# Four scan groups ahead of the routed experts instead of three, with the scatters spread over two of them and twelve mixture additions moved to VectorE

## The chip, the cores and the metric

The kernel runs on one core of a Trainium2 chip. The metric is the device time of one execution in microseconds (us); lower is better. TensorE is called PE here (PEld is its weight load), VectorE DVE, ScalarE ACT, GpSimd POOL, and SP is the engine that issues most DMAs.

## What is computed

The reference is two transformer-like layers over 4096 rows of 256 numbers. Layer 0 (chunked linear attention plus a dense mixture of 16 small experts) is not touched by the change. Layer 1 is:

```python
xn = _layernorm(x)
# scan branch: 4 recurrences per row, of which each row mixes 2
g, v, d = (einsum('bsd,mde->mbse', xn, W) + b for W, b in ((Wg, bg), (Wv, bv), (Wd, bd)))
h = _linear_scan(sigmoid(g) * tanh(v), 0.001 + 0.998 * sigmoid(d))   # h_t = a_t h_{t-1} + x_t
scan = einsum('bsm,mbsd->bsd', comb, h)                              # comb: softmax over the top 2 of 4
# routed branch: each row goes to one of 8 experts
top_idx = argmax(xn @ gate_w.T + gate_b + expert_bias)
ffn = relu(xn @ w1[e] + b1[e]) @ w2[e] + b2[e]                       # e = top_idx of the row
out = x + scan + ffn
```

## The kernel before

The 4096 rows are cut into 8 **groups** of 512. Block A computes layer 0, group by group. Block RBC computes layer 1 in three stages, and each engine has its own program, written out in order:

1. **Scan groups ahead of the slots** (`for g in range(B_FIRST)`, `B_FIRST = 3`: groups 0, 1 and 2, unrolled).
2. **23 slots** of the routed branch (`every_slot`): up to 256 rows of one expert each, taken from `xs_d`, written to `y_d`.
3. **The scan groups that remain** (`Fori(B_FIRST, GROUPS)`), a loop of 33.86 us per group.

A scan group has 8 **steps** `(g, i)`, one for each of 4 recurrences and 2 halves of the columns. In a step PE makes three products of 512 columns (`scan_products`, 18 matmuls); ACT applies the three functions and makes `a_b`; DVE makes `xs_b`, the scan `h_b`, and the product with the mixture weight (into `accO` for the first two steps, into `hw_b` for the other six); in those six steps POOL adds `hw_b` to `accO` (`mix`; the last two go to `accT`). PE turns `accT` of group g-1 into rows (`to_rows`, 8 transposes, which wait for the last of those additions) after the step `rows_step(g)` of group g, and DVE takes the rows up one step later (`total`). PE may be two steps ahead of ACT, since a step has three of six PSUM banks; ACT's step waits for `xs_b` of two steps before; `hw_b` and `h_b` have two buffers each, so DVE's product of step i waits for the addition of step i-2, and the first product of a group waits for all additions of the group before.

Between these lies the routing. After step (1, 0) DVE computes in `slot_rows` where each row goes (`pos_i`, semaphore `r_pos`) and which expert each slot has (`slot_e`, `r_slot`). POOL then writes the 4096 normalised rows into `xs_d` by 32 indirect DMAs, 4 for each group of rows: `scatter`, at the eight steps that `SCATTER_AT` lists, each in POOL's queue ahead of that step's addition. SP loads the rows for them (`load_xn1`, four buffers, so loads 4 to 7 wait for scatters 0 to 3), loads the first expert's weights after `r_slot`, and loads the first slot's rows after all scatters have landed (`all_scattered`). In the last group ahead of the slots PE transposes these rows (`rows_T`) after step 6; DVE splits the weights (`w1_half`) after steps 5 and 6 and the rows (`rows_lo`) after step 6. The first slot on PE waits for `rows_lo`.

After the slots POOL gathers each row's expert result from `y_d`: for group 2, then for groups 0 and 1, whose scan results wait in `first_res`; then for each group of the loop at its step 5 (`gather_rows`). DVE adds the gathered rows of groups 0 and 1 to `first_res` in the last group's steps 5 and 6.

Of the kernel before, what the change touches and what calls it, by code (L numbers as in the profile page):

```python
# [56 lines left out]
N_STAGE = 4  # L57
B_FIRST = 3
KB = 1024


def build(nc, a, out):
# [106 lines left out]
    y_b = rb("y_b", [P, JT, D], F32)  # L169
    first_res = rb("first_res", [P, 2, JT, D], F32)  # L170
    accT = rb("accT", [P, DC, GT], F32)
# [26 lines left out]
    w2_l = rc("w2_l", [P, FJ, D], F32R)  # L198
    first_y = Region(at_raw)("first_y", [P, 2, JT, D], F32)
    xn1_r = Region(at_w2)("xn1_r", [P, XN_RING, JT, D], F32)  # L200
# [323 lines left out]
    def zero(g):  # L524
        return isinstance(g, int) and g == 0
# [561 lines left out]
    def rows_step(g):  # L1087

        return {1: 4, 2: 3}.get(g, 2) if isinstance(g, int) else 2

# [24 lines left out]
    with nc.Block("RBC") as block:  # L1115

        @block.sync
        def _(sp):
# [18 lines left out]
            def body(g, last=False):  # L1137
                if not last:
                    load_x1T(g + 1)
                    load_comb(g + 1)  # L1140
                if not zero(g):
                    wait_alone(sp, fin_ok, g)
                    if not (isinstance(g, int) and g <= B_FIRST - 1):
                        sp.dma_start(out_v[bass.ds(g - 1, 1)].rearrange("a p j d -> p (a j) d"),
                                     x1_b[:]).then_inc(out_st, 16)
                        wait_alone(sp, out_st, 16 * (g - 2))
                sp.dma_start(x1_b[:], x1_d[bass.ds(g, 1)].rearrange("a p j d -> p (a j) d")).then_inc(x1b_in, 16)
# [33 lines left out]
            sp.wait_ge(comb_st, 32)  # L1181
            for g in range(XN_RING, GROUPS):
                load_xn1(g)

            def expert(n):
# [64 lines left out]
            load_rows(0, 0)  # L1250
            body(2)
            e = expert(1)
# [8 lines left out]
            body(GROUPS - 1, True)  # L1261
            for g in (0, 1):
                sp.wait_ge(first_ok, g + 1)
                sp.dma_start(out_v[g], first_res[:, g]).then_inc(first_st, 16)
# [4 lines left out]
            sp.wait_ge(first_st, 32)  # L1269
            sp.wait_ge(out_st, 16 * (GROUPS - 1))  # L1270

# [201 lines left out]
        def _(pool):  # L1473
# [31 lines left out]

            SCATTER_AT = [(1, 1), (1, 2), (1, 3), (1, 4), (1, 6), (1, 7), (2, 0), (2, 2)]

# [23 lines left out]
            def body(g):  # L1531
                if zero(g):
                    xs(0)
                for i in range(MC):
# [6 lines left out]
                    if i == GATHER_STEP and not isinstance(g, int):  # L1541
                        gather_rows(g)
                    if i >= DC:
                        mix(g, i)
# [6 lines left out]
            gather(y_b, pos_i[:, (B_FIRST - 1) * JT:B_FIRST * JT], y_in)  # L1551
            for g in (0, 1):
                gather(first_y[:, g], pos_i[:, g * JT:(g + 1) * JT], first_y_in)
# [4 lines left out]
        def _(dve):  # L1558
# [22 lines left out]

            def slot_rows():

                dve.wait_ge(r_cum, 1)
                cum = ps[:, 7, 0:256].rearrange("p (t e) -> p t e", e=E1)
                link(dve.tensor_copy(tot[:], ps[:, 7, 256:512].rearrange("p (t e) -> p e t", e=E1)))
# [3 lines left out]
                for half in (0, 1):  # L1590
# [18 lines left out]
                                              op0=ALU.mult, op1=ALU.subtract))  # L1609

                link(dve.tensor_tensor(incl[:], incl[:], tot[:], ALU.subtract))
                link(dve.tensor_tensor(incl[:], incl[:], pair0[:].unsqueeze(2).to_broadcast((P, E1, TILES)), ALU.add))
# [6 lines left out]
                link(dve.tensor_reduce(rmax[:], rt1[:], AX.X, ALU.add))  # L1619
                dve.tensor_copy(pos_i[:], rmax[:]).then_inc(r_pos, 1)  # L1620

                se = (P, N_ROUND * ROUND, E1)
# [13 lines left out]
            def step(g, i):  # L1636
# [19 lines left out]
                elif not zero(g):  # L1656
# [4 lines left out]
                                  comb_b[:, bass.ds(ring(g), 1), :, m, :].rearrange("p a t q -> p (a t) q"),  # L1661
                                  ALU.mult).then_inc(hw_ok, 1)

            def total(g):

                dve.wait_ge(x1b_in, 16 * (g + 1))
                if isinstance(g, int) and g < B_FIRST - 1:
                    dve.wait_ge(fin_full, g + 1)
                    dve.tensor_tensor(first_res[:, g], side4, x1_b[:], ALU.add).then_inc(fin_ok, 1)
                    return  # L1670
                dve.wait_ge(y_in, 64 * (g - 1))
                dve.tensor_tensor(x1_b[:], x1_b[:], y_b[:], ALU.add).then_inc(fin_sum, 1)
                dve.wait_ge(fin_sum, g - 1)
                dve.wait_ge(fin_full, g + 1)
# [71 lines left out]
            for g in range(1, B_FIRST):  # L1746
                for i in range(MC):
                    step(g, i)
                    if g == 1 and i == 0:
                        slot_rows()  # L1750
                    if i == rows_step(g) + 1:
# [16 lines left out]
            for i in range(MC):  # L1768
                step(g, i)
                if i == rows_step(g) + 1:  # L1770
                    total(g - 1)
                if i in (5, 6):
                    if i == 5:
                        dve.wait_ge(first_y_in, 2 * 64)
                    dve.tensor_tensor(first_res[:, i - 5], first_res[:, i - 5], first_y[:, i - 5],
                                      ALU.add).then_inc(first_ok, 1)
# [36 lines left out]
```

## Time and profile before

| | us |
|---|---|
| median of 3 runs | 1093.1 (1092.13 to 1093.76) |
| the profiled execution | 1092.9 |
| its span, first to last instruction | 1091.1 |
| PE busy | 1048.5 (96%) |
| DVE busy | 768.5 (70%) |
| ACT busy | 636.7 (58%) |
| POOL busy | 403.3 (37%) |

The span is 1.8 us shorter than the execution's time. Busy shares are averages over stages with different limits. Of PE the idle time counts, by place and by what ended it, together with the clock that was granted; of the other engines it counts who waits for them.

### The profile page before, as it was taken

The page shows a single profiled execution, that of the slowest core. Times are in us where ns is not written, and L with a number is a line of the kernel's source. Part 1 is how long each engine was busy: PE and PEld are TensorE (multiplying, and loading weights), DVE is VectorE, ACT ScalarE, POOL GpSimd, SP SyncE. Part 2 cuts the span into 40 slices and gives each one's busy share as a digit, 9 for nine tenths or more (in the row PEclk, how much of TensorE's full clock was granted, in tenths as well). Part 3 has the DMA queues.
Part 4 walks back from the last instruction along what each step waited for, and adds up shares of the span by engine and source line. Part 5 has one row for each costly group of instructions (what it writes and reads, how often), then busy time and mean ns, then how long its engine had stood idle before and what let it go on. Part 6 is the DMA issues. An engine that isn't in the chain of part 4 may idle for free. (4 is left out here: it accounts for less than half of the span.)

```text
span 1091.1 us, 20708 instructions
## 1 busy us (share of the span) xinstructions
PE 1048.5 (96%) x6692; PEld 938.3 (86%) x6692; DVE 768.5 (70%) x1263; ACT 636.7 (58%) x1152; POOL 403.3 (37%) x332
## 2 busy tenths in 40 slices
PE   6999999999999999999988978999999999999995
PEld 5898988989888898987866758999999998888884
DVE  5865657556565755667689668777777774888777
ACT  4554444444444444444554557888888984666663
POOL 3344443534444353443454871000000004553346
PEclk9999999999999999999999988999999999999998
DMA  5225011110101112012344556788777864422313
GB/s 175 69 79 182 27 38 58 39 58 0 58 38 38 58 38 96 0 42 95 128 161 163 188 208 206 249 251 257 246 258 242 264 204 142 139 96 83 109 38 116
DMA packets 72680, 134.70 MB, mean 123 GB/s; under 512 B 10048, under 2 KB 42688, under 8 KB 71616
## 3 DMA queue, kind: packets, MB, share of 16 engines
q1 hardware_dynamic: 63280, 120.65, 33.2%
q0 software_dynamic: 3072, 8.39, 2.3%
q10 hardware_dynamic: 6288, 5.16, 1.4%
q8 instruction: 21, 0.34, 0.1%
q14 instruction: 19, 0.16, 0.1%
HBM read 98.72 MB, written 35.45 MB: 123 GB/s over the span
## 5 line engine op out<-in xcount | busy, mean ns | idle before, releaser
L651 POOL TENSOR_TENSOR acc<-acc,ytmp 128x512 f32<-128x512 f32 x120 | 156.4, 1304 | 251.3 <-ACT ytmp L739 237.5
L1378 ACT ACTIVATE act_o<-ps,scan_bias 128x512 f32<-128x512 f32 x192 | 128.4, 687 | 112.2 <-PE ps L373 81.4
L803 DVE SCALAR_TENSOR_TENSOR hT_l<-ps,hT_h 128x512 fp32r<-128x512 f32 x128 | 87.7, 685 | 116.8 <-ACT hT_h L702 116.8
L739 ACT ACTIVATE ytmp<-ps,sel 128x256 f32<-128x256 f32 x256 | 107.4, 471 | 101.5 <-PE ps L950 100.9
L371 PE MATMUL ps<-x1T,WB_h 128*128 (+1 forms) x384 | 154.0, 401 | 4.9 <-POOL WB_l L522 2.7
L373 PE MATMUL ps<-x1T,WB_l 128*128 (+1 forms) x384 | 151.4, 394 | 0.0
L372 PE MATMUL ps<-x1T,WB_h 128*128 (+1 forms) x384 | 150.7, 392 | 0.0
L948 PE MATMUL ps<-vals_h,hT_h 128*128 128x256 f32 x512 | 145.3, 284 | 2.3 <-DVE hT_l L803 2.3
L949 PE MATMUL ps<-vals_l,hT_h 128*128 128x256 f32 x512 | 143.8, 281 | 0.0
L950 PE MATMUL ps<-vals_h,hT_l 128*128 128x256 f32 x512 | 143.7, 281 | 0.0
L702 ACT ACTIVATE hT_h<-ps 128x512 fp32r<-128x512 f32 x128 | 76.4, 597 | 99.9 <-PE ps L373 99.8
L1648 DVE TENSOR_TENSOR_SCAN h_b<-a_b,hstate,xs_b 128x512 f32<-128x512 f32 x64 | 94.2, 1472 | 28.4 <-ACT a_b L1383 21.1
L371 PE MATMUL ps<-sT_h,w_h 128*128 128x256 f32 (+1 forms) x368 | 103.6, 281 | 5.0 <-issue 5.0
L371 PE MATMUL ps<-xT_h,keys_h 128*128 128x512 f32 x256 | 105.4, 412 | 0.8 <-DVE xT_l L412 0.8
L948 PEld LDWEIGHTS ps<-vals_h,hT_h 128*128 128x128 f32 x512 | 96.6, 189 | 11.0 <-DVE hT_l L803 3.3
L839 DVE SCALAR_TENSOR_TENSOR acc<-ps,sel,acc 128x256 f32<-128x256 f32 x240 | 103.9, 474 | 3.0 <-PE ps L950 2.9
L372 PE MATMUL ps<-sT_l,w_h 128*128 128x256 f32 (+1 forms) x368 | 103.8, 282 | 0.0
L373 PE MATMUL ps<-sT_h,w_l 128*128 128x256 f32 (+1 forms) x368 | 103.7, 282 | 0.0
L372 PE MATMUL ps<-xT_l,keys_h 128*128 128x512 f32 x256 | 101.4, 396 | 0.0
L373 PE MATMUL ps<-xT_h,keys_l 128*128 128x512 f32 x256 | 101.4, 396 | 0.0
L949 PEld LDWEIGHTS ps<-vals_l,hT_h 128*128 128x128 f32 x512 | 96.4, 188 | 4.4
L950 PEld LDWEIGHTS ps<-vals_h,hT_l 128*128 128x128 f32 x512 | 97.0, 189 | 0.0
(218 smaller groups left out, 2604.7 us busy)
## 6 DMA issues: line engine op xcount, KB each, us to landing
raw<-w SPq DMA_DIRECT2D x92, 512.0 KB, 5.1
x1T<-xT_d SPq DMA_DIRECT2D x16, 512.0 KB
comb_b<-comb_d SPq DMA_DIRECT2D x8, 1024.0 KB
xs_d<-zeros ACTq DMA_DIRECT2D x1, 4992.0 KB, 18.7
x_in<-x SPq DMA_DIRECT2D x8, 512.0 KB, 3.9
x_d<-x SPq DMA_DIRECT2D x8, 512.0 KB, 4.2
xn_d<-xn SPq DMA_DIRECT2D x8, 512.0 KB, 2.6
xT_d<-nT_h SPq DMA_DIRECT2D x8, 512.0 KB, 2.7
```

The source lines that it names most:

```text
L371: pe.matmul(dst, wh, xh, start=start, stop=False)
L372: pe.matmul(dst, wh, xl, start=False, stop=False)
L373: return pe.matmul(dst, wl, xh, start=False, stop=stop)
L651: pool.tensor_tensor(dst[:, 2:4, :], acc[:, 2:4, :], ytmp[:, k % 2, :, :], ALU.add).then_inc(acc23, 1)
L739: act.activation(ytmp[:, k % 2, j - 2, :], yb(k, j), ACT.Copy, scale=sel[:, j, k:k + 1]).then_inc(y_23, 1)
L803: dve.scalar_tensor_tensor(out=hT_l[:, k % 2, :], in0=ps[:, k % 2, :], scalar=0.0, in1=hT_h[:, k % 2, :].bitcast(F32), op0=ALU.max, op1=AL ...
L839: dve.scalar_tensor_tensor(out=dst[:, j, :], in0=yb(k, j), scalar=sel[:, j, k:k + 1], in1=acc[:, j, :], op0=ALU.mult, op1=ALU.add).then_in ...
L948: pe.matmul(yb(k, j), hT_h[:, k % 2, s], vals_h[:, k, :], start=True, stop=False)
L949: pe.matmul(yb(k, j), hT_h[:, k % 2, s], vals_l[:, k, :], start=False, stop=False)
L950: last_mm = pe.matmul(yb(k, j), hT_l[:, k % 2, s], vals_h[:, k, :], start=False, stop=True)
L1378: act.activation(act_o[:, i % 2, w, :], ps[:, 3 * (i % 2) + w, :], func, bias=scan_bias[:, w, i:i + 1]).then_inc(act_g, 1)
L1648: dve.tensor_tensor_scan(h_b[:, i % 2, :], a_b[:, i % 2, :], xs_b[:, i % 2, :], hstate[:, i:i + 1], ALU.mult, ALU.add).then_inc(scan_ok, 1)
```

## The change

- `B_FIRST` is 4: group 3 moves from the loop to the groups ahead of the slots. The work ahead of the slots that was tied to the last such group (`w1_half`, `rows_T`, `rows_lo`, the slot's first loads) moves with it, from group 2 to group 3.
- The eight scatters, in steps (1,1) to (2,2) before, stand at (1,3), (1,5), (1,7), (2,0), (2,1), (2,2), (2,4) and (2,6).
- The additions of groups 2 and 3 (`mixed_on_dve`) move from POOL to DVE, 6 in each; POOL issues none in these groups.
- `slot_rows` is cut in three: `count_blocks` after step (1,0), `row_positions` (which ends in `r_pos`) after (1,1), `expert_table` (which ends in `r_slot`) after (2,1).
- `rows_step(1)` is 5, not 4: the rows of group 0 are turned one step later.
- On SP, loads 4 to 6 of `load_xn1` come after `body(1)`, then `body(2)`, then load 7, then the expert's weights and the first slot's rows; `body(3)` comes where `body(2)` was.
- Three groups' results wait to the end instead of two: `first_res` has a third part, POOL gathers 4 more times between the slots and the loop, DVE adds a third part in the last group (steps 4, 5, 6), and three stores precede the last one.

```diff
-B_FIRST = 3
+B_FIRST = 4
...
-        return {1: 4, 2: 3}.get(g, 2) if isinstance(g, int) else 2
+        return {1: 5, 2: 3}.get(g, 2) if isinstance(g, int) else 2
+
+    def mixed_on_dve(g):
+
+        return isinstance(g, int) and 2 <= g < B_FIRST
...
             body(1)
             sp.wait_ge(comb_st, 32)
-            for g in range(XN_RING, GROUPS):
+            for g in range(XN_RING, GROUPS - 1):
                 load_xn1(g)
+            body(2)
+            load_xn1(GROUPS - 1)
...
             all_scattered(sp)
             load_rows(0, 0)
-            body(2)
+            body(3)
...
-            SCATTER_AT = [(1, 1), (1, 2), (1, 3), (1, 4), (1, 6), (1, 7), (2, 0), (2, 2)]
+            SCATTER_AT = [(1, 3), (1, 5), (1, 7), (2, 0), (2, 1), (2, 2), (2, 4), (2, 6)]
...
-                    if i >= DC:
+                    if i >= DC and not mixed_on_dve(g):
                         mix(g, i)
...
             gather(y_b, pos_i[:, (B_FIRST - 1) * JT:B_FIRST * JT], y_in)
-            for g in (0, 1):
+            for g in range(B_FIRST - 1):
                 gather(first_y[:, g], pos_i[:, g * JT:(g + 1) * JT], first_y_in)
...
+                if i >= DC and mixed_on_dve(g):
+                    if i >= MC - DC:
+                        dve.wait_ge(fin_full, g)
+                    dve.wait_ge(hw_ok, n + 1)
+                    mixed = accT if i >= MC - DC else accO
+                    dve.tensor_tensor(mixed[:, c, :], accO[:, c, :], hw_b[:, i % 2, :], ALU.add).then_inc(acc_ok, 1)
...
-                    if g == 1 and i == 0:
-                        slot_rows()
+                    if (g, i) == (1, 0):
+                        count_blocks()
+                    if (g, i) == (1, 1):
+                        row_positions()
+                    if (g, i) == (2, 1):
+                        expert_table()
...
-                if i in (5, 6):
-                    if i == 5:
-                        dve.wait_ge(first_y_in, 2 * 64)
-                    dve.tensor_tensor(first_res[:, i - 5], first_res[:, i - 5], first_y[:, i - 5],
+                if 4 <= i < 4 + B_FIRST - 1:
+                    if i == 4:
+                        dve.wait_ge(first_y_in, 64 * (B_FIRST - 1))
+                    dve.tensor_tensor(first_res[i - 4], first_res[i - 4], first_y[:, i - 4],
                                       ALU.add).then_inc(first_ok, 1)
```

## Rows read from the trace of the kernel before

**Rows 1.** The page, section 1: busy time, share, instructions

```profile
PE 1048.5 (96%) x6692; PEld 938.3 (86%) x6692; DVE 768.5 (70%) x1263; ACT 636.7 (58%) x1152; POOL 403.3 (37%) x332
```

**Rows 2.** Windows: stretch, length, busy time (instructions) by engine, granted clock, DMA

```profile
599.00:633.00 34.00, 28.00 (x124) 22.24 (x122) 19.79 (x27) 16.36 (x27) 28.87 (x25) 0.96 0.62 216
...
662.00:664.00 2.00, 2.00 (x11) 2.00 (x11) 2.00 (x2) 0.00 (x0) 1.85 (x1) 0.50 0.14 47
...
1014.00:1048.00 34.00, 34.00 (x154) 28.00 (x153) 27.32 (x35) 21.45 (x33) 15.89 (x11) 1.00 0.23 79
```

**Rows 3.** Timeline of PE: start, length, instruction, [idle before it]

```profile
594.63 1.03 PE L1284 MATMUL ps<-ident,accT 128*128 128x128 f32 x8
...
632.97 1.11 PE L1284 MATMUL ps<-ident,accT 128*128 128x128 f32 x4 [5.55 <-POOL accT L1502]
...
658.85 0.55 PE L371 MATMUL ps<-sT_h,w_h 128*128 128x256 f32 x1 [4.98 <-issue]
...
953.41 1.03 PE L1284 MATMUL ps<-ident,accT 128*128 128x128 f32 x8
...
987.27 1.04 PE L1284 MATMUL ps<-ident,accT 128*128 128x128 f32 x8
```

**Rows 4.** Timeline of DVE, same columns

```profile
580.90 0.42 DVE L1586 COPY tot<-ps 128x256 f32<-128x256 f32 x1
...
586.88 0.43 DVE L1611 TENSOR_TENSOR incl<-incl,tot 128x256 f32<-128x256 f32 x1
...
590.85 0.17 DVE L1624 TENSOR_SCALAR sblk<-sblk 128x8 f32<-128x8 f32 x1
...
594.31 0.68 DVE L1642 TENSOR_TENSOR xs_b<-act_o 128x512 f32<-128x512 f32 x1
...
636.40 0.68 DVE L1642 TENSOR_TENSOR xs_b<-act_o 128x512 f32<-128x512 f32 x1
...
639.16 0.68 DVE L1642 TENSOR_TENSOR xs_b<-act_o 128x512 f32<-128x512 f32 x1
...
647.82 1.21 DVE L1669 TENSOR_TENSOR first_res<-ps,x_b 128x1024 f32<-128x1024 f32 x1
...
656.92 1.22 DVE L1686 TENSOR_TENSOR w_l<-raw,w_h 128x1024 fp32r<-128x1024 f32 x1
658.06 0.68 DVE L1691 TENSOR_TENSOR sT_l<-ps,sT_h 128x512 fp32r<-128x512 f32 x1
...
1081.57 1.74 DVE L1659 TENSOR_TENSOR hw_b<-h_b,comb_b 128x512 f32<-128x512 f32 x1 [1.89 <-POOL accO L1502]
```

**Rows 5.** Waits of PE, 560 to 660: total us, times, longest

```profile
PE ps L371 <- ACT act_o L1378: 1.7, 2, 1.3
PE ps L1319 <- DVE first_res L1669: 1.1, 1, 1.1
```

**Rows 6.** Timeline of POOL, same columns

```profile
602.70 1.30 POOL L1502 TENSOR_TENSOR accO<-accO,hw_b 128x512 f32<-128x512 f32 x1
...
620.97 1.59 POOL L1515 DMA_INDIRECT xs_d<-xn_r,pos_i  x1 [0.30 <-issue]
...
629.39 0.96 POOL L1515 DMA_INDIRECT xs_d<-xn_r,pos_i  x1 [0.30 <-issue]
...
631.64 1.28 POOL L1502 TENSOR_TENSOR accT<-accO,hw_b 128x512 f32<-128x512 f32 x1
...
936.20 1.68 POOL L1502 TENSOR_TENSOR accO<-accO,hw_b 128x512 f32<-128x512 f32 x1 [3.19 <-DVE hw_b L1659]
```

**Rows 7.** Timeline of ACT, same columns

```profile
654.68 0.63 ACT L1383 ACTIVATE a_b<-act_o 128x512 f32<-128x512 f32 x1
```

**Rows 8.** DMA issues, 530 to 680: KB each, median us to landing

```profile
xn_r<-xn_d SPq DMA_DIRECT2D x8, 512.0 KB, 7.3
```

**Rows 9.** Timeline of PE in block A, same columns as rows 3

```profile
516.33 0.39 PE L948 MATMUL ps<-vals_h,hT_h 128*128 128x256 f32 x1 [1.90 <-DVE hT_l L803]
516.55 0.28 PE L949 MATMUL ps<-vals_l,hT_h 128*128 128x256 f32 x1
```

More of the change, by code:

```diff
@@ L169, in build @@
     y_b = rb("y_b", [P, JT, D], F32)
-    first_res = rb("first_res", [P, 2, JT, D], F32)
+    first_ab = Region(start_a)("first_ab", [P, 2, JT, D], F32)
+    first_c = rb("first_c", [P, JT, D], F32)
+    first_res = [first_ab[:, 0], first_ab[:, 1], first_c[:]]
     accT = rb("accT", [P, DC, GT], F32)
@@ L198, in build @@
     w2_l = rc("w2_l", [P, FJ, D], F32R)
-    first_y = Region(at_raw)("first_y", [P, 2, JT, D], F32)
+    first_y = Region(at_raw)("first_y", [P, B_FIRST - 1, JT, D], F32)
     xn1_r = Region(at_w2)("xn1_r", [P, XN_RING, JT, D], F32)
@@ L1145, in body @@
                                      x1_b[:]).then_inc(out_st, 16)
-                        wait_alone(sp, out_st, 16 * (g - 2))
+                        wait_alone(sp, out_st, 16 * (g - B_FIRST + 1))
                 sp.dma_start(x1_b[:], x1_d[bass.ds(g, 1)].rearrange("a p j d -> p (a j) d")).then_inc(x1b_in, 16)
@@ L1261, in _ @@
             body(GROUPS - 1, True)
-            for g in (0, 1):
+            for g in range(B_FIRST - 1):
                 sp.wait_ge(first_ok, g + 1)
-                sp.dma_start(out_v[g], first_res[:, g]).then_inc(first_st, 16)
+                sp.dma_start(out_v[g], first_res[g]).then_inc(first_st, 16)
             for half in (0, 1):
@@ L1268, in _ @@
                 sp.dma_start(out_v[GROUPS - 1][:, tiles, :], x1_b[:, tiles, :]).then_inc(out_st, 16)
-            sp.wait_ge(first_st, 32)
-            sp.wait_ge(out_st, 16 * (GROUPS - 1))
+            sp.wait_ge(first_st, 16 * (B_FIRST - 1))
+            sp.wait_ge(out_st, 16 * (GROUPS - B_FIRST + 2))
         @block.tensor
@@ L1551, in _ @@
             gather(y_b, pos_i[:, (B_FIRST - 1) * JT:B_FIRST * JT], y_in)
-            for g in (0, 1):
+            for g in range(B_FIRST - 1):
                 gather(first_y[:, g], pos_i[:, g * JT:(g + 1) * JT], first_y_in)
@@ L1580, in choose_expert, with count_blocks @@
                 dve.tensor_tensor(onehot[:], rt1[:], rmax[:].unsqueeze(2).to_broadcast(r), ALU.is_equal).then_inc(r_hot, 1)
-            def slot_rows():
+            def count_blocks():
                 dve.wait_ge(r_cum, 1)
-                cum = ps[:, 7, 0:256].rearrange("p (t e) -> p t e", e=E1)
                 link(dve.tensor_copy(tot[:], ps[:, 7, 256:512].rearrange("p (t e) -> p e t", e=E1)))
@@ L1609, in slot_rows, with row_positions @@
                                               op0=ALU.mult, op1=ALU.subtract))
+            def row_positions():
+                cum = ps[:, 7, 0:256].rearrange("p (t e) -> p t e", e=E1)
                 link(dve.tensor_tensor(incl[:], incl[:], tot[:], ALU.subtract))
@@ L1620, in slot_rows, with expert_table @@
                 dve.tensor_copy(pos_i[:], rmax[:]).then_inc(r_pos, 1)
+            def expert_table():
                 se = (P, N_ROUND * ROUND, E1)
@@ L1667, in total @@
                 if isinstance(g, int) and g < B_FIRST - 1:
+                    if zero(g):
+                        dve.wait_ge(wb_lo2, 3)
                     dve.wait_ge(fin_full, g + 1)
-                    dve.tensor_tensor(first_res[:, g], side4, x1_b[:], ALU.add).then_inc(fin_ok, 1)
+                    dve.tensor_tensor(first_res[g], side4, x1_b[:], ALU.add).then_inc(fin_ok, 1)
                     return
-                dve.wait_ge(y_in, 64 * (g - 1))
+                dve.wait_ge(y_in, 64 * (g - B_FIRST + 2))
                 dve.tensor_tensor(x1_b[:], x1_b[:], y_b[:], ALU.add).then_inc(fin_sum, 1)
-                dve.wait_ge(fin_sum, g - 1)
+                dve.wait_ge(fin_sum, g - B_FIRST + 2)
                 dve.wait_ge(fin_full, g + 1)
```

## The prediction

> **What bounds the kernel now.** I read the page first: PE is busy 96% of the span [rows 1], so a change off PE can give back only the stretches in which PE waits or runs at half clock. The windows by stage show where these lie [rows 2]. In the loop after the slots PE is busy 34.00 of 34.00 us at clock 1.00; a loop group takes 987.27 - 953.41 = 33.86 us of PE alone [rows 3], and a step (33.86 - 0.85) / 8 = 4.13 us (0.85 for the eight transposes: their 1.03 less an overlap with the next matmul, an estimate). From 599 to 633, ahead of the slots, PE is busy 28.00 of 34.00 at clock 0.96, while POOL, with its scatters, is busy 28.87 [rows 2]. PE's waits there are: 5.55 us in `to_rows(1)`, which waits for POOL's last `accT` of group 1, then half clock for some matmuls; 4.98 us before the first slot, which the view calls "issue" but which is the wait for `rows_lo`, since that ends at 658.74 and PE goes on at 658.85 [rows 3, 4]; 1.7 us for ACT, which stands behind DVE's `slot_rows`; 1.1 us for DVE's rows [rows 5]. The first slot begins at half clock (0.50 at 662 to 664 [rows 2]). So the stage is paced by the chain POOL (scatter, addition), then DVE, then PE.
>
> **The change, part by part.** I write S for the start of the first slot on PE, 658.85 us before [rows 3]. The change adds one group ahead of S and takes one from the loop. The new time is the old one, plus the growth of S, minus 33.86, plus what the slots, the loop and the tail lose or gain.
>
> *Routing on DVE.* `count_blocks` costs 586.88 - 580.90 = 5.98 us, `row_positions` 590.85 - 586.88 = 3.97, `expert_table` 594.31 - 590.85 = 3.46; a DVE step without additions 639.16 - 636.40 = 2.76 [rows 4]. Nothing ahead of 580.90 changes. So step (1,1) begins at 586.88 instead of 594.31, `pos_i` is there one step (2.76) later than before, at 593.6, and step (1,2) is done at 580.90 + 5.98 + 2.76 + 3.97 + 2.76 = 596.4. The `xs_b` on which ACT waited for (1,3) comes 7.4 us earlier, which ends the 1.7 us that PE waited for ACT. PE, at 594.63 then done with step (1,4) [rows 3], goes on at once with (1,5), and turns group 0's rows behind that.
>
> *POOL in group 1.* Before, from 602.70 to 631.64 + 1.28 = 632.92, it did 6 additions of 1.30 and 4 scatters, so a scatter costs (30.22 - 7.8) / 4 = 5.6 us (1.4 for each of its 4 instructions) [rows 6]. Now group 1 has three scatters: from 596.4 on, 6 x 1.30 + 3 x 5.6 = 24.6, so the last `accT` is done at 621.0, not 632.92. PE comes to `to_rows(1)` after seven more steps and one set of transposes: 594.63 + 7 x 4.13 + 0.85 = 624.4. The 5.55 us wait and its half clock fall away, with 3.4 us to spare. Behind the scatters stand only additions; DVE's product (1,5) waits for addition 3 behind the first scatter, and (1,7) for addition 5, done before 613.5, and PE needs neither for two steps more. DVE's first product of group 2 does wait for all six: DVE stands still until 621.0, and ACT and PE pass it, being two steps ahead.
>
> *The five scatters beside group 2.* They lie on a POOL that has no additions, so nobody waits behind them until the last has landed.
>
> *DVE from 621.0.* An added `tensor_tensor` costs 0.68 and, since it waits for the product before it, no overlap: 0.77 in all, an estimate, and so a step with it 3.53: less than PE's 4.13. The queue is then product (2,0) 0.6; (2,1) 2.76; `expert_table` 3.46; six steps of 3.53 = 21.2; `total(1)` 1.2 [rows 4]; (3,0) and (3,1) 5.5; (3,2) to (3,4) 10.6; `total(2)` 1.2: 46.5 us, to 667.6. PE, from 594.63 with 17 steps and three sets of transposes, ends (3,5) at 667.4. ACT's `a_b` is ready 1.44 us behind PE's step (654.68 + 0.63 [rows 7], against the end of PE's last step before the slots, 658.85 - 4.98 = 653.87 [rows 3]), at 668.8, so DVE has nearly caught up. Step (3,5), counted from 668.1, 3.53; `w1_half` 1.14; (3,6) 3.53; `w1_half` 1.14; `rows_lo` 0.68 [rows 4]; 0.1 to PE: **S = 678.2**. PE ends its own groups at 594.63 + 19 x 4.13 + 3 x 0.85 + 0.4 = 676.1, so it still waits 2.1 us there instead of 4.98. Of the twelve additions only the last two, which stand in front of `rows_lo`, cost time here, 1.5 us; the others are hidden under PE's steps.
>
> *SP's queue.* x1T for group 3 now stands behind load 6, which waits for scatter 2. That is issued by 619.7; taking for the landing, and for each load behind it, the 7.3 us of such a load [rows 8], it is there by 635, against 641.8, when PE starts group 3. Load 7 stands behind `total(1)`, 639.7 on DVE: 7.3 + a scatter of 5.6 + 7.3 to land + 7.3 for the first slot's rows gives 667.2, against PE's `rows_T` at 671.5. Both are hidden, with 4 to 7 us of cover; late, they would hold PE one for one.
>
> *After the slots.* Four more gathers, 4 x 1.4 = 5.6 us on POOL ahead of the additions. POOL waited 3.19 us for DVE before the third addition of that group [rows 6], and DVE has 1.3 us a step to spare against PE; a delay of 2.4 us that is left dies out on PE's two steps of lead. I take 0; 2.4 at most. The third `first_res` addition (1.14) in the last group lies ahead of a 1.89 us wait of DVE for POOL [rows 4]: 0, at most 0.5 if it slows POOL's copy. Its store is issued while that wait lasts, ahead of the last group's.
>
> *The first slot's clock.* After a wait of 4.98 it ran at half clock, to 664 or so: 5.2 us for 2.6 us of work. After 1.90 us of idling in block A the next matmuls ran at full clock (0.28 [rows 9]); 2.1 is near that, but the slot's other engines may not let PE use it all: I book 0 and keep -2.6 as the lower end.
>
> **The sum.** 678.2 - 658.85 - 33.86 = -14.5. Against the profiled execution, 1092.9: **1078.4 us**. That execution is 0.2 below the median of the runs, which I leave as it is.
>
> One rule speaks against the change. Scatter instructions took between 0.96 us, with DVE idle, and 1.59 us with DVE working [rows 6]. The Trainium skill, page "SBUF — State Buffer", summary for kernel authors, advises not to hide DMAs issued by GpSimd under VectorE work, because their descriptors wait while VectorE is in its fast modes; its section on who interferes with whom exempts two-input additions. The trace shows a lengthening and no halt; what it would come to here, 1084.3, is the second rival below.
>
> **The rivals.**
> 1. *The sum holds*: 1074.5 to 1081.5.
> 2. *Scatters are stretched by DVE.* In group 1 DVE is less often held up than before. With all 12 instructions at 1.59 + 0.30 instead of 1.4, `accT` is 12 x 0.49 = 5.9 us late, DVE's queue with it, one for one: S 684.1, 1084.3. For it: the 1.59 row. Against it: my 5.6 already holds such instructions, since DVE ran beside half of them.
> 3. *The waits only move.* If the scatters, pressed into fewer gaps, still end behind PE's `to_rows(1)`, and `rows_lo` still comes 5 us late, only the 1.7 us for ACT is won: 1092.9 - 1.7 = 1091.2. It needs `accT` at 630, three scatters of 8.6 us each; no row is near.
> 4. *Slower: DVE becomes the bound of group 2.* Beside POOL's additions a DVE operation of 0.68 took 1.74 [rows 4]. If the five scatters beside group 2 did the same to its 20 tensor operations (8 steps' `xs_b` and products, six additions, less what lies ahead of 621.0), DVE's queue grows by 20 x 1.06 = 21.2 and S with it: 1099.6. It turns the sign from 0.73 us an operation on. Against it: the DVE step that I took, 636.40 to 639.16, ran beside a scatter, undisturbed.
>
> **How the numbers follow.** Chances: the sum 0.71, stretched scatters 0.18, moved waits 0.06, slower 0.05. The range of 1074.5 to 1084.5 takes in the first two: below, the -2.6 of the clock and the 1.5 of the additions, if DVE has caught up by then (4.1, cut to 3.9); above, rival 2, which also covers the 2.4 and 0.5 behind the slots. About 0.2% (2.2 us) is what a measurement of this kernel can tell from no change; rivals 1 and 2 are faster by more, 0.89; 3 is the same, 0.06; 4 is slower, 0.05.
>
> **What would show it.** Right: in the profile of after, PE has no wait for `accT` until the last group, one wait of about 2 us before the first slot, S at 678 and a loop period of 33.86; POOL's last `accT` of group 1 ends at 621; DVE operations in groups 2 and 3 stay at 0.68 and 1.28. Wrong: PE waits for x1T at group 3 or for the slot's rows (SP's queue), scatter instructions beyond 1.6 us, DVE operations of 1.7 us in group 2, or a first loop group longer than 33.9.

## The result and the profile after

| | before | after |
|---|---|---|
| time, us (median; lowest to highest of four) | 1093.29 (1092.13 to 1093.76) | 1085.62 (1085.28 to 1086.01) |
| the profiled execution, us | 1092.9 | 1085.92 |
| its span, us | 1091.1 | 1084.1 |

The ratio is 0.993, with a 95% interval of 0.9918 to 0.9941: 7.7 us faster. The forecast was 14.5 us faster, 1078.4, with 1074.5 to 1084.5 as its range; the time lies 1.1 us above the upper end. The sign came out, and so did the mechanism ahead of the slots; of the size about half did.

The page of the kernel after, section 1 (busy time, share, instructions; before in [rows 1]):

```profile
PE 1046.7 (97%) x6692; PEld 936.3 (86%) x6692; DVE 774.4 (71%) x1275; ACT 637.4 (59%) x1152; POOL 384.8 (35%) x319
```

Windows of the kernel after (stretch, length, busy time by engine, granted clock, DMA share, GB/s; before in [rows 2]):

```profile
601.00:627.00 26.00, 26.00 (x120) 21.35 (x119) 18.80 (x26) 15.02 (x23) 22.70 (x18) 1.00 0.36 124
655.00:680.00 25.00, 23.81 (x111) 19.32 (x109) 23.88 (x35) 17.77 (x27) 2.41 (x2) 1.00 0.47 163
680.00:685.00 5.00, 2.86 (x24) 2.89 (x25) 4.77 (x8) 2.15 (x3) 0.00 (x0) 1.00 0.41 123
944.00:957.00 13.00, 10.40 (x47) 8.21 (x45) 6.59 (x9) 4.06 (x8) 10.39 (x10) 0.99 0.38 116
1014.00:1048.00 34.00, 34.00 (x157) 28.02 (x155) 27.39 (x35) 21.46 (x33) 15.89 (x11) 1.00 0.14 46
```

In group 1 PE is now busy throughout (26.00 of 26.00); the 5.55 us wait of [rows 3] is gone. But there is a new hole, 944 to 957, in the first group of the loop, where PE is busy 10.40 of 13.00. The timeline of PE says where (start, length, instruction, [idle before it]):

```profile
601.37 0.82 PE L1292 MATMUL ps<-ident,accT 128*128 128x128 f32 x6
...
627.00 1.04 PE L1292 MATMUL ps<-ident,accT 128*128 128x128 f32 x8
...
682.14 0.36 PE L373 MATMUL ps<-sT_h,w_h 128*128 128x256 f32 x1 [3.33 <-issue]
...
940.90 1.03 PE L1292 MATMUL ps<-ident,accT 128*128 128x128 f32 x8
...
956.91 0.79 PE L373 MATMUL ps<-x1T,WB_h 128*128 x1 [2.60 <-ACT act_o L1386]
...
979.50 0.71 PE L1292 MATMUL ps<-ident,accT 128*128 128x128 f32 x5
...
1013.35 0.82 PE L1292 MATMUL ps<-ident,accT 128*128 128x128 f32 x6
...
1074.60 1.09 PE L1292 MATMUL ps<-ident,accT 128*128 128x128 f32 x4 [5.74 <-POOL accT L1510]
1078.64 1.12 PE L1292 MATMUL ps<-ident,accT 128*128 128x128 f32 x4 [2.96 <-POOL accT L1510]
```

L1292 is `to_rows` (x5 and x6 where the view's window ended before the eighth transpose). From the start of one to the next, the first loop group takes 979.50 - 940.90 = 38.60 us, the next 1013.35 - 979.50 = 33.85, as in [rows 3]. PE's wait there is for ACT, and the timeline of ACT in that group shows it late (same columns):

```profile
943.36 0.69 ACT L1386 ACTIVATE act_o<-ps,scan_bias 128x512 f32<-128x512 f32 x1 [0.85 <-PE ps L375]
945.58 0.69 ACT L1386 ACTIVATE act_o<-ps,scan_bias 128x512 f32<-128x512 f32 x1 [1.52 <-PE ps L375]
948.42 0.69 ACT L1386 ACTIVATE act_o<-ps,scan_bias 128x512 f32<-128x512 f32 x1 [2.16 <-PE ps L375]
...
951.99 0.69 ACT L1386 ACTIVATE act_o<-ps,scan_bias 128x512 f32<-128x512 f32 x1 [2.16 <-PE ps L375]
955.59 0.69 ACT L1386 ACTIVATE act_o<-ps,scan_bias 128x512 f32<-128x512 f32 x1 [2.91 <-PE ps L375]
```

An activation should follow the last one by a third of a step, 1.38 us, that is after 0.69 us of idling; here they follow by 2.2 to 3.6. The view names PE's product as what ended the idling. PE had made these products long before: from its transposes at 940.90 to its stop at 954.31 lie some nine products of 1.38 us (an estimate from these rows). The second and the fifth of them end, at 944.70 and 948.82, with these matmuls:

```profile
944.31 0.39 PE L375 MATMUL ps<-x1T,WB_l 128*128 x1
...
948.43 0.39 PE L375 MATMUL ps<-x1T,WB_l 128*128 x1
```

What came late is the signal. By the trace's own times of semaphore updates, `b_full`, by which PE tells ACT of a product, was raised for these two at 945.55 and 955.57, and for the next four, which had ended at 950.19 to 954.32, in one burst from 955.65 to 955.87. Each late activation starts 0.02 to 0.03 us behind its signal, so ACT was ready and waited for PE's signals, which came up to 6.75 us behind the products. Where the texts below say that ACT is held, it is held by this. PE in turn stopped at 954.31 because ACT had not emptied the banks that it needed next. POOL's sixteen gathers run from 931.93 to 954.04, and ACT's last long gap ends at 955.59.

POOL in group 1 and DVE's start into group 2 (same columns; L1523 is a scatter, L1510 an addition):

```profile
598.79 1.67 POOL L1510 TENSOR_TENSOR accO<-accO,hw_b 128x512 f32<-128x512 f32 x1 [17.43 <-DVE hw_b L1672]
...
606.57 2.85 POOL L1510 TENSOR_TENSOR accO<-accO,hw_b 128x512 f32<-128x512 f32 x2
...
615.33 1.61 POOL L1510 TENSOR_TENSOR accO<-accO,hw_b 128x512 f32<-128x512 f32 x1
...
618.35 1.25 POOL L1523 DMA_INDIRECT xs_d<-xn_r,pos_i  x1 [0.16 <-issue]
...
624.07 1.31 POOL L1510 TENSOR_TENSOR accT<-accO,hw_b 128x512 f32<-128x512 f32 x1
```

```profile
583.16 0.42 DVE L1593 COPY tot<-ps 128x256 f32<-128x256 f32 x1
...
625.48 0.69 DVE L1672 TENSOR_TENSOR accO<-h_b,comb_b 128x512 f32<-128x512 f32 x1 [4.58 <-POOL accT L1510]
```

The last `accT` of group 1 ends at 625.38, and DVE has waited 4.58 us for it.

**The balance.** In the profiled pair the span fell by 7.0 us. By the terms of the sum:

| term | forecast | trace | difference |
|---|---|---|---|
| start of `count_blocks` on DVE (580.90 before) | 0 | 583.16 | +2.26 |
| from there to the last `accT` of group 1 | 40.1 | 42.2 | +2.1 |
| from there to the first slot, S | 57.2 | 56.8 | -0.4 |
| S to the first `to_rows` of the loop (260.71 before) | 0 | 258.76 | -1.95 |
| first loop group (33.85 before) | 0 | 38.60 | +4.75 |
| last group and end (27.9 + 8.2 before) | 0 | 27.4 + 9.5 | +0.76 |

-14.5 + 2.26 + 2.1 - 0.4 - 1.95 + 4.75 + 0.76 = -7.0.

### The profile page after: what moved, and what is told of

It reads as the page before. It is cut to its first block and busy times, and to the rows that moved or that the text cites. A ratio compares the mean times of both kernels' runs of the same rounds, so it can differ in the third digit from the quotient of the medians.

```text
span 1084.1 us, 20593 instructions
## 1 busy us (share of the span) xinstructions
PE 1046.7 (97%) x6692; PEld 936.3 (86%) x6692; DVE 774.4 (71%) x1275; ACT 637.4 (59%) x1152; POOL 384.8 (35%) x319
## 5 line engine op out<-in xcount | busy, mean ns | idle before, releaser
L373 PE MATMUL ps<-x1T,WB_h 128*128 128x512 f32 (+1 forms) x384 | 154.9, 403 | 6.0 <-POOL WB_l L524 3.0
L375 PE MATMUL ps<-x1T,WB_l 128*128 128x512 f32 (+1 forms) x384 | 151.9, 396 | 0.0
L374 PE MATMUL ps<-x1T,WB_h 128*128 128x512 f32 (+1 forms) x384 | 151.3, 394 | 0.0
L1661 DVE TENSOR_TENSOR_SCAN h_b<-a_b,hstate,xs_b 128x512 f32<-128x512 f32 x64 | 98.4, 1537 | 27.1 <-ACT a_b L1391 17.2
L1530 POOL DMA_INDIRECT y_b<-y_d,pos_i x4 | 5.4, 1342 | 275.1 <-DMA y_d<-y_sb 274.2
```

The costliest lines, as they stand in the source:

```text
L373: pe.matmul(dst, wh, xh, start=start, stop=False)
L374: pe.matmul(dst, wh, xl, start=False, stop=False)
L375: return pe.matmul(dst, wl, xh, start=False, stop=stop)
L1661: dve.tensor_tensor_scan(h_b[:, i % 2, :], a_b[:, i % 2, :], xs_b[:, i % 2, :], hstate[:, i:i + 1], ALU.mult, ALU.add).then_inc(scan_ok, 1)
```

## The experiments

### The first loop group

**Gathers spread.** GpSimd's loop groups written out, the twelve gathers of `first_y` behind groups 4, 5 and 6:

```diff
-            for g in range(B_FIRST - 1):
-                gather(first_y[:, g], ...)
-            with pool.Fori(B_FIRST, GROUPS) as g:
+            for g in range(B_FIRST, GROUPS):
                 body(g)
+                n = g - B_FIRST
+                if n < B_FIRST - 1:
+                    gather(first_y[:, n], ...)
```

> The changed kernel; GpSimd's four loop groups are written out, the four gathers of y_b stay ahead of them, and the twelve of first_y go behind the loop groups 4, 5 and 6, four behind each. Theory A (the gathers ahead of the loop hold ScalarE in the first pass): first loop group 33.9 instead of 38.6 us, and 1085.6 - 4.7 = 1080.9 us. Rival B (something else in the changed kernel): first loop group 38.6 and 1085.6. Rival C (gathers hold ScalarE wherever they lie beside the scan): the 4.7 us come back as 1 to 2 us in each of groups 5, 6 and 7, and the time is 1084 to 1086.

Measured: 1079.75 us (1079.35 to 1081.20), ratio to before 0.9875 (0.9858 to 0.9891). The first loop group takes 973.40 - 939.55 = 33.85 us, PE's signals come 0.01 to 0.02 us behind the products, and ACT in it is regular:

```profile
942.01 0.69 ACT L1386 ACTIVATE act_o<-ps,scan_bias 128x512 f32<-128x512 f32 x1 [0.85 <-PE ps L375]
943.38 0.69 ACT L1386 ACTIVATE act_o<-ps,scan_bias 128x512 f32<-128x512 f32 x1 [0.69 <-PE ps L375]
944.76 0.69 ACT L1386 ACTIVATE act_o<-ps,scan_bias 128x512 f32<-128x512 f32 x1 [0.69 <-PE ps L375]
```

Theory A holds: without those gathers the group is whole, and the kernel is some 5 us faster than the changed one. Rival C falls: four gathers beside a later group cost nothing there.

**Four gathers more in the kernel before**, twice:

```diff
             for g in (0, 1):
                 gather(first_y[:, g], ...)
+            gather(first_y[:, 2], pos_i[:, 0:JT], more_in)
```

> The kernel before, with four gathers more between the twelve that it has and the loop (the rows of part 0 once more, into a third buffer that nothing reads). Theory A, ScalarE is held in the loop's first pass for as long as the gathers run: sixteen gathers hold it as in the changed kernel, the first loop group (start of one to_rows on TensorE to the next) grows from 33.85 to about 38.6 us, and the time from 1093.3 to about 1098. Rival B, the 4.75 us come from something else of the changed kernel (its fourth group written out, the additions on VectorE, another ring position): the first loop group stays at 33.9 and the time within 0.5 us of 1093.3.

> The kernel before with the four gathers more, once more, for a second trace: of its six executions five lay at 1096.5 to 1098.7 us and the traced one at 1093.2. Theory A: a trace of a long one shows the first loop group at 37 to 39 us, with ScalarE's idle stretches of 2 to 3 us in its first pass for as long as the gathers run, and TensorE waiting for act_o. Otherwise the added time stands elsewhere (the slots, or group 1) and theory A has no support from this kernel.

Measured: 1097.67 us, median of six, ratio 1.0038 (1.0024 to 1.0053); five of them at 1096.5 to 1098.7, and one, the traced one, at 1093.2. In that trace ACT is late by three activations (1.51, 2.14 and 1.45 us of idling), catches up, and PE never waits (34.05 us). The second time the traced execution took 1097.31, and the group takes 957.50 - 920.64 = 36.86 us. PE and ACT there:

```profile
936.78 0.50 PE L371 MATMUL ps<-x1T,WB_h 128*128 x1 [2.72 <-ACT act_o L1379]
```

```profile
925.44 0.69 ACT L1379 ACTIVATE act_o<-ps,scan_bias 128x512 f32<-128x512 f32 x1 [1.65 <-PE ps L373]
928.29 0.69 ACT L1379 ACTIVATE act_o<-ps,scan_bias 128x512 f32<-128x512 f32 x1 [2.16 <-PE ps L373]
...
933.97 0.69 ACT L1379 ACTIVATE act_o<-ps,scan_bias 128x512 f32<-128x512 f32 x1 [4.26 <-PE ps L373]
```

So the fourth group, the additions on DVE and the ring positions have no part in it: four gathers more do it in the kernel before, in most executions. And the kernel before had it already. With its twelve gathers, ACT's timeline of before reads:

```profile
924.26 0.69 ACT L1378 ACTIVATE act_o<-ps,scan_bias 128x512 f32<-128x512 f32 x1 [1.54 <-PE ps L373]
927.11 0.69 ACT L1378 ACTIVATE act_o<-ps,scan_bias 128x512 f32<-128x512 f32 x1 [2.17 <-PE ps L373]
```

PE's signals for these two came at 924.23 and 927.08, for products that had ended at 923.36 and 924.73. ACT lost some 2.3 us there and made it up again inside PE's two steps of lead. The step from twelve to sixteen used up that lead.

**The twelve beside group 5**, twice: as the spread gathers, but all twelve behind group 4.

> The changed kernel; GpSimd's loop group 4 is written out, and all twelve gathers of first_y stand behind it, so that they run beside group 5, the second pass of the other engines' loops. Theory A1 (what is held is the first pass of the loop alone): groups 4 and 5 at 33.9 us each, ScalarE's idle stretches in group 5 no longer than in group 6, and about 1081 us. Rival C (a stream of gathers holds ScalarE in any pass): group 5 takes 37 to 39 us and the time is 1085 or so. In between: the twelve run for about 15 us and put off two additions of group 5 on GpSimd by about 4 us, which could cost up to 2 us by itself; VectorE would then be seen to wait for accO, and not ScalarE late.

> The kernel with the twelve gathers behind group 4 once more, beside the run with new code, for a second trace: 1080.4 us, groups 4 and 5 at 33.85 us; ScalarE's idle stretches in group 5 at 0.7 to 0.9 us but for one of 1.5.

Measured: 1080.44 and 1080.53 us; groups 4 and 5 at 33.85 us in both; one idle stretch of ACT of 1.5 us in each. The long hold is one of group 4, not of twelve gathers anywhere.

**ACT's group 4 written out**, then DVE's too, with the sixteen gathers where the change has them:

```diff
-            with act.Fori(B_FIRST, GROUPS) as g:
+            for i in range(MC):
+                step(B_FIRST, i)
+            with act.Fori(B_FIRST + 1, GROUPS) as g:
```

> The changed kernel, sixteen gathers ahead of the loop as in it; on ScalarE alone group 4 is written out, so that its loop is entered with group 5, when the gathers are over. Theory F (what the gathers hold is the first pass of a loop's code): ScalarE's idle stretches in group 4 stay at 0.7 to 0.9 us, the first loop group takes 33.9 instead of 38.6 us, and the time is 1081 us, or somewhat more as far as VectorE, still in the first pass of its own loop, is held too (its idle stretches of 1.5 us there). Rival G (the gathers hold ScalarE in group 4, loop or not): idle stretches of 2 to 3 us, 38 us and 1085.6 us as before.

> As the run before it, with group 4 written out on VectorE as well. Theory F: no idle stretch of ScalarE or VectorE over 0.9 us (0.2 us) without a late partner in group 4, first loop group 33.9 us and about 1081 us. Rival G: 38 us and 1085.6 us. If ScalarE's copy alone is already 1081, this one adds nothing and is the same.

Measured: 1080.34 (1080.09 to 1082.41) and 1081.41 us (1079.48 to 1082.83). The group takes 33.85 and 34.65 us (one trace each). But ACT is not free: 1.52 us twice in the first trace, 1.52 and 3.64 in the second, where PE waits 0.53 us for it. Writing the group out shortens the hold by enough to hide it; it does not take it away. Neither F nor G holds as it was put.

**Sixty-four bytes a row.** On top of the spread gathers, twelve dummy ones in the old place that fetch 64 bytes of a row, not 1 KB.

> The kernel with the gathers of first_y spread over the loop groups (1079.75 us), and ahead of its loop twelve gathers more in their old place, with the same lists of rows but 64 bytes of each row instead of 1 KB, into a buffer that nothing reads: a sixteenth of the bytes, as many instructions on GpSimd and as many rows. Theory M (the bytes and the time on the DMA engines hold ScalarE in the first pass): no hold, first loop group 33.6 to 33.9 and 1079.7 us, up to 1 us more as GpSimd's first additions are put off. Rival N (the gather instructions or the number of rows do it): idle stretches of 2 to 3 us on ScalarE in group 4, first loop group 37 to 38.6 us, and 1083 to 1084.5.

Measured: 1085.09 us (1081.96 to 1086.13). The group takes 974.64 - 937.99 = 36.65 us, and ACT idles as above:

```profile
942.65 0.69 ACT L1389 ACTIVATE act_o<-ps,scan_bias 128x512 f32<-128x512 f32 x1 [1.51 <-PE ps L377]
945.49 0.69 ACT L1389 ACTIVATE act_o<-ps,scan_bias 128x512 f32<-128x512 f32 x1 [2.16 <-PE ps L377]
...
951.15 0.69 ACT L1389 ACTIVATE act_o<-ps,scan_bias 128x512 f32<-128x512 f32 x1 [4.25 <-PE ps L377]
```

Theory M falls: with a sixteenth of the bytes the hold is there as before (38.60 us in the changed kernel, 36.86 in the kernel before with sixteen gathers). Whether it is the gather instructions or the rows that they fetch was not told apart.

**New code in group 5; sixteen gathers in group 5.** The first writes ACT's groups 4 and 5 out one after the other, with the twelve gathers beside group 5. The second puts sixteen there in one stream, with the additions of group 5 on DVE so that GpSimd's lateness plays no part, and with the loops of both written out.

> The kernel with the twelve gathers of first_y behind group 4, beside group 5 (1080.4 us, group 5 at 33.9 us, ScalarE's longest idle stretch there 1.5 us, once); here ScalarE's groups 4 and 5 are written out one after the other, so that group 5 is code that it runs for the first time. Theory R (gathers hold ScalarE in code that it has not run yet): idle stretches of 1.5 to 3.6 us, several in a row, beside the twelve gathers in group 5, group 5 up to 2 us longer in some executions, 1080.4 to 1082.5 us. Rival T (it is the place, the start of the scan after the slots, and not the code): group 5 as in the kernel with the loop, no row of idle stretches over 0.9 us but the one, and 1080.4 us.

> The kernel with the gathers of first_y behind group 4, beside group 5, with four more behind them (part 0 once more, into a buffer that nothing reads but the wait for it): sixteen in one stream. So that GpSimd's additions are not late by the stream itself, VectorE makes those of group 5, and its loop groups are written out. Theory W (the length of the stream: from about the tenth gather on ScalarE is held, wherever it lies): idle stretches of 1.5 to 3.6 us on ScalarE over the last six gathers, group 5 at 35 to 39 us, 1082 to 1085 us. Rival T (the place behind the slots): ScalarE's idle stretches in group 5 at 0.7 to 1 us with one of 1.5 at most, group 5 at 33.9 us and 1080 to 1081 us.

Measured: 1080.44 and 1080.94 us. With new code one idle stretch of 1.44 us, as without. With sixteen gathers, from 969.03 to 994.29, none at all, up to the last of them; some of its rows:

```profile
984.81 0.69 ACT L1387 ACTIVATE act_o<-ps,scan_bias 128x512 f32<-128x512 f32 x1 [0.69 <-issue]
986.18 0.69 ACT L1387 ACTIVATE act_o<-ps,scan_bias 128x512 f32<-128x512 f32 x1 [0.69 <-PE ps L375]
988.93 0.69 ACT L1387 ACTIVATE act_o<-ps,scan_bias 128x512 f32<-128x512 f32 x1 [0.69 <-issue]
```

R and W fall. That leaves rival T, the place behind the slots; but the place is not all of it either. The same pattern stands in group 2, ahead of the slots, beside the scatters, in four of the kernels below: the three with the third scatter moved and the one with all additions on GpSimd. ACT in the first of them (`e11_seventh_free`):

```profile
631.11 0.69 ACT L1386 ACTIVATE act_o<-ps,scan_bias 128x512 f32<-128x512 f32 x1 [1.30 <-PE ps L375]
633.98 0.69 ACT L1386 ACTIVATE act_o<-ps,scan_bias 128x512 f32<-128x512 f32 x1 [2.18 <-PE ps L375]
```

PE's signals for these came at 631.09 and 633.96, for products that had ended at 630.30 and 631.67. The two places have in common that PE runs their code for the first time: group 2 is written out, and the first group behind the slots is the first pass of PE's loop, of which group 5 is the second. No run changed PE's loop, so this rival is untested. It cannot be all of it, since in group 2 of the changed kernel, beside the scatters too, no signal that the trace has comes more than 0.15 us late.

### The first slot

**The changed kernel once more.**

> The changed kernel once more, for a second trace. If the 2.3 us by which its first trace lay behind the kernel before ahead of group 1 are a matter of the execution: first to_rows at 596 to 597.5 us instead of 601.4, first slot S at 679.3 to 680.5 instead of 682.1, a wait of about 4.4 us in front of it, the slots 1.9 us longer (half clock at their start), first loop group 37.7 to 38.6, and a time within 1 us of 1085.6. If they belong to the change: to_rows at 601 again and S at 682.

Measured: 1084.31 us (1080.18 to 1085.53). The execution of 1080.18, near the time of the spread gathers, has no trace that could show whether the hold was missing in it. In the second trace, of an execution of 1085.53 us, DVE begins `count_blocks` at 582.09 and the first loop group takes 38.45 us. Over all traces in which neither these groups nor the scatters were touched it begins at 579.4 to 583.2, from there to the last `accT` of group 1 it is 42.2 us each time, and from that to S 56.8. By the terms set for this run it lies in between (first `to_rows` at 598.27, S at 681.09); but over all these traces the start of `count_blocks` scatters on both sides of the 580.90 of before, while the 42.2 us recur. So the +2.26 belongs to the execution and the +2.1 to the change. The wait before the first slot is 2.6 to 4.4 us in these traces.

**Group 3's additions back on GpSimd**, then all of them:

```diff
     def mixed_on_dve(g):
-        return isinstance(g, int) and 2 <= g < B_FIRST
+        return isinstance(g, int) and g == 2
```

> The changed kernel, with the additions of group 3 back on GpSimd, which has no scatters left by then; only those of group 2 stay on VectorE. Theory D (VectorE's chain from the last addition of group 1 to the first slot sets the start S, 682.1, and group 3's six additions are 0.68 us each in it): the chain is 4 us shorter, TensorE's wait of 3.3 us ahead of the first slot goes, S is 678.8 to 679.5; the first slot then gets no full clock from that wait, which gives back up to 2 us: 1082.5 to 1085 us. Rival E (the additions on GpSimd slow the VectorE operations beside them from 0.68 to 1.7 us, as in group 1, six or more times 1 us): S 683 to 685 and 1086.5 to 1088.5 us.

> The changed kernel with no addition on VectorE: those of groups 2 and 3 stand on GpSimd, in group 2 between the scatters. Theory H (moving them was needed): a scatter of 5.6 to 6.4 us stands in front of most additions of group 2, VectorE's next product waits for them as in the kernel before, its chain from the last addition of group 1 to the first slot grows from 56.8 to 62 to 68 us, and the time is 1088 to 1094. Rival K (VectorE is the bound of groups 2 and 3, and 12 additions of 0.69 us less in its chain gain more than the waits cost): 1081 to 1085.

Measured: 1083.73 us (1083.44 to 1084.34) and 1089.67 (1086.38 to 1089.91). With group 3's additions on GpSimd the chain from `accT` to S is 56.1 us instead of 56.8: it loses five additions of 0.69 ahead of `sT_l`, and the DVE operations beside GpSimd's additions grow:

```profile
662.00 2.14 DVE L1661 TENSOR_TENSOR_SCAN h_b<-a_b,hstate,xs_b 128x512 f32<-128x512 f32 x1
...
669.71 2.15 DVE L1661 TENSOR_TENSOR_SCAN h_b<-a_b,hstate,xs_b 128x512 f32<-128x512 f32 x1
...
673.70 1.79 DVE L1655 TENSOR_TENSOR xs_b<-act_o 128x512 f32<-128x512 f32 x1
```

1.28 became 2.14 twice, and 0.68 became 1.79 once. The Trainium skill, page "SBUF — State Buffer", summary for kernel authors, says that a VectorE instruction with two inputs in SBUF and a GpSimd one that reads SBUF exclude each other; these rows agree. Neither D nor E: in S it is nearly a draw, and the 1 to 2 us of the medians are not resolved further here. With all the additions on GpSimd, between the scatters, the chain is 61.5 us and PE waits for the `accT` of group 2 as well:

```profile
659.21 0.63 PE L1292 MATMUL ps<-ident,accT 128*128 128x128 f32 x4 [3.53 <-POOL accT L1510]
...
685.34 0.36 PE L373 MATMUL ps<-sT_h,w_h 128*128 128x256 f32 x1 [1.69 <-ACT act_o L1386]
```

H holds, at its low end: moving the additions was worth 4 to 5 us.

**The third scatter behind the last addition of group 1.**

```diff
-            SCATTER_AT = [(1, 3), (1, 5), (1, 7), (2, 0), (2, 1), (2, 2), (2, 4), (2, 6)]
+            SCATTER_AT = [(1, 3), (1, 5), (2, 0), (2, 1), (2, 2), (2, 3), (2, 4), (2, 6)]
```

> The changed kernel with the third scatter not ahead of the last addition of group 1 but behind it (step (2, 0), and the following ones one step on). Theory P (that scatter of 5.7 us, behind which the addition waits although its product is there 5 us earlier, starts VectorE's chain of 56.8 us late): accT of step (1, 7) ends 37 us after the count of blocks begins instead of 42.2, the first slot S goes from 98.9 to 94.5 us behind that count, where TensorE's own end takes over and its wait of 3.3 to 4.4 us is gone, and with it the half clock behind that wait (up to 2.2 us): 1085 - 4.4 = 1080.6, down to 1078.5 us. Rival Q (the scatters end later and the rows come late, or ScalarE becomes the bound of groups 2 and 3): S moves by less than 1.5 us and the time is 1083.5 to 1085.

Measured: 1084.78 us (1082.16 to 1084.98). The addition now ends at 620.39, 37.3 us behind the start of the count:

```profile
618.80 1.59 POOL L1510 TENSOR_TENSOR accT<-accO,hw_b 128x512 f32<-128x512 f32 x1 [0.72 <-DVE hw_b L1672]
620.55 1.72 POOL L1523 DMA_INDIRECT xs_d<-xn_r,pos_i  x1 [0.16 <-issue]
```

But S comes 97.4 us behind the count instead of 98.9: of 4.9 us, 1.5 arrive. The chain from `accT` is 60.1 us now, with DVE waiting for ACT's `a_b` three times (0.68, 1.40 and 0.23 us). Rival Q, in its second form: ACT, which follows PE's products, is what comes late next.

**All together, and without the earlier `sT_l`.** Spread gathers, each part added by DVE in its own group (5, 6, 7) instead of all in the last, and the third scatter moved; in the first version DVE also makes `sT_l` of the first slot one step earlier.

> Three edits on the changed kernel at once: the gathers of first_y spread over the loop groups and their additions made where each part has come (VectorE's loop written out, one addition in each of the groups 5, 6 and 7), the third scatter behind the last addition of group 1, and sT_l of the first slot made one step earlier on VectorE. By the runs so far: 1079.75 for the gathers spread; S 4.4 us earlier and full clock at the first slot by theory P, 2 to 6 us; the end of the last group 0.5 to 1.5 us earlier as two additions leave it: 1073 to 1077 us. If theory P is wrong: 1078 to 1079.5.

> The combined version (1078.9 us) without the earlier sT_l: gathers and their additions spread over the loop groups, third scatter behind the last addition of group 1. Theory U (the earlier first slot only met ScalarE's and VectorE's unfinished work of group 3, so that the slots took 262.8 instead of 260.4 us): the first slot 97.4 us behind the count of blocks, the slots 260 us or less, both together 357 us instead of 357.9, and 1077.9 us. Rival V (the slots' length belongs to the execution): 1079.5 us, 1 us more than the combined version.

Measured: 1078.86 us (1077.96 to 1080.27), ratio 0.9862 (0.9846 to 0.9879), and without the earlier `sT_l` 1077.35 (1075.69 to 1079.05), ratio 0.9853 (0.9832 to 0.9875). PE without it:

```profile
678.93 0.36 PE L373 MATMUL ps<-sT_h,w_h 128*128 128x256 f32 x1 [2.14 <-issue]
...
937.70 1.03 PE L1292 MATMUL ps<-ident,accT 128*128 128x128 f32 x8
...
971.55 1.04 PE L1292 MATMUL ps<-ident,accT 128*128 128x128 f32 x8
...
1064.98 1.09 PE L1292 MATMUL ps<-ident,accT 128*128 128x128 f32 x4 [4.07 <-POOL accT L1510]
1069.02 1.12 PE L1292 MATMUL ps<-ident,accT 128*128 128x128 f32 x4 [2.96 <-POOL accT L1510]
```

With the earlier `sT_l` the first slot starts at once, 95.1 us behind the count, but the slots then take 262.8 us, with waits of 0.96 and 1.07 us for DVE and of 1.60 us for the second block's rows; without it S is 97.4 behind and the slots take 258.8. Together 357.9 against 356.2: the traces speak for theory U; the two medians agree with it, but the single times overlap. The wait for `accT` in the last group is 4.07 us instead of 5.74, which is the gain of DVE's two additions less there. This version is faster than both kernels.

## Why the prediction missed

**What held.** The mechanism: one group ahead of the slots hides what stood uncovered there. PE does not wait at `to_rows(1)` any more; the loop period taken off was 33.86; the DVE operations in groups 2 and 3 stay at 0.68 and 1.28 us; DVE's chain from the last `accT` of group 1 to S was forecast at 57.2 us and is 56.8; SP's queue holds nobody. "Waits only move" and "DVE becomes the bound of group 2" did not happen. The rule of the Trainium skill that was set against the change (page "SBUF — State Buffer", summary for kernel authors) did not bite either: the three scatters of group 1 took 5.9, 5.7 and 5.7 us against 5.6, one of their instructions 1.94 us, and those beside group 2 up to 1.61 us an instruction with nobody waiting.

**The step that failed: "After the slots. Four more gathers ... I take 0; 2.4 at most."** It cost 4.75 us in the one trace and 4.6 in the other. The step asked what four gathers do to their own queue, to POOL's additions and to DVE behind them, and that part was right: POOL's third addition still waited 3.45 us for DVE. It never asked about PE's signals to ACT, which share no queue with them, and none of the four rivals did; only the last sign of being wrong, "a first loop group longer than 33.9", covered it. Yet the trace of before showed ACT late by 1.54 and 2.17 us beside the last of its gathers, at 924.26 and 927.11; I had not read ACT's timeline in the loop. The prediction leaned on "PE's two steps of lead" to swallow the delay, without seeing that twelve gathers already drew on it. With the gathers spread, the kernel came to 1079.75, inside the range and 1.4 above the forecast.

**A term mis-sized: POOL in group 1.** Forecast 6 x 1.30 + 3 x 5.6 = 24.6 us, measured 625.38 - 598.79 = 26.6. The six additions took 8.7 us instead of 7.8, because three of them, which began while a DVE operation ran, took 1.59 to 1.67; the other three took 1.28 to 1.31, like those of before ([rows 6]), of which the one at 602.70 met a DVE operation too, but there it was DVE's that was stretched, to 1.96 us; the scatters took 17.3 instead of 16.8; the gap of 0.16 to 0.19 before each scatter had been left out. The 2 us go to S one for one, since DVE stands behind the last `accT`; PE's wait before the slot was 3.33 us and not 2.1.

**Two terms of the execution.** Group 1 began 2.26 us later than in the trace of before, in code that is the same; over the other traces of the changed kernel and its variants it begins at 579.4 to 583.05 us. And the first slot ran at full clock in this trace (granted 1.00 from 680 to 685, against the 0.50 of [rows 2]), worth 1.95 us; in eleven other traces of the changed kernel and its variants 15 to 25 of its first matmuls ran at half clock. In the kernels with group 3's additions on DVE and `sT_l` in its old place, the stretch from S to `to_rows` follows their number: 258.8 us with one, 259.5 to 259.6 with 15 to 17, 260.3 to 260.5 with 23 to 25. They nearly cancel, which is luck.

**The tail.** The third `first_res` addition was booked at 0, at most 0.5; the end of the kernel came 0.76 later. Taking two of the three out of the last group shortened PE's wait there by 1.67 us.

**The range.** It failed because its upper end was set by the scatters alone, 1084.3, and the 2.4 behind the slots was taken as covered by it, rather than added to the 2 us by which POOL could be late.

**What stays open.** Why PE's signals to ACT come late. It is shown that gathers beside the first group behind the slots bring it about, and that it is over by about their end; that neither their bytes, nor a stream of twelve or sixteen beside group 5, nor code that ACT runs for the first time in group 5 makes a long hold; and, by the times of the signals, that ACT itself was ready. In ten of the eleven traces that show it behind the slots, it begins with the second or third activation of step 3; with ACT's group written out it is weaker, which the late signals alone do not explain. Code that PE runs for the first time is a rival that no run tried, and the gather instructions were not told apart from the rows that they fetch.

## What to carry to other kernels

Before work is added to a queue that seems idle, read the timelines of all engines in that stretch, those too that share no queue and no data with it, and the signals between them, and look how much of the lead between engines is used up already: here twelve gathers cost nothing and sixteen cost 4.7 us. Work that nobody needs soon is better dealt out in small portions over later groups than put in one lump in front of a loop. And an operation's price is to be taken from a row with the same neighbours: an addition took 1.3 us, and 1.6 where a VectorE operation held it up.

## What the runs showed of the hardware

- Beside a stream of sixteen indirect DMAs issued by GpSimd, TensorE's signals to ScalarE came up to 6.75 us behind its products (the kernel after), and ScalarE's activations started one in 2.2 to 4.9 us instead of one in 1.38, in the first scan group behind the slots; with a sixteenth of the bytes of twelve of them it was the same. In four traces signals came up to 2.3 to 3.8 us late in group 2 too, beside the scatters.
- How long PE ran at half clock after its wait before the first slot did not follow the length of the wait. After 3.33 us (the kernel after) one of the first matmuls was slow, after 2.14 (the two edits) one, after 2.12 (the third scatter moved) 15, after 2.62 (twelve gathers late, again) 17, after 4.41 (spread gathers) 23.
- Executions of kernels that are the same up to there began `count_blocks` up to 3.8 us apart (579.4 to 583.2 us), and on one chip up to 3.6 (579.41 and 583.05), more than most terms of the sum.
